# Convolving nine of sixteen slot groups straight from float32, and moving normalising and scaling between engines

**Profile.** One profiled execution on the slowest core, in us unless ns is written; L12 is line 12 of the kernel. 1 busy time (PEld: TensorE's weight loads), 2 busy tenths in 40 slices (PEclk: granted clock), 3 DMA queues, 4 the chain that ended last, 5 costly groups with the idle time before them and its releaser, 6 DMA issues.

```text
span 89.1 us, 1268 instructions; the slowest of 8 cores (86.6 to 89.1 us)
## 1 busy us (share of the span) xinstructions
PE 54.1 (61%) x316; PEld 24.6 (28%) x316; DVE 68.9 (77%) x193; ACT 54.4 (61%) x110; POOL 56.8 (64%) x131
## 2 busy tenths in 40 slices
PE   0000005219568008999898999799789999992000
PEld 0000001003011003545425533364234636560000
DVE  0217997996999999899998899399999079996500
ACT  6001385199855876877995786694866978860000
POOL 7200073066950966992889188998898888988600
PEclk9999999999999999999999999999999999999975
DMA  1979999999999820000000000000006026679995
GB/s 20 260 171 304 319 305 336 344 335 335 342 355 300 256 89 4 0 0 0 0 11 0 0 0 0 0 0 0 0 0 177 11 73 202 196 210 284 284 287 171
DMA packets 10374, 13.32 MB, mean 149 GB/s; under 512 B 384, under 2 KB 8832, under 8 KB 9728
## 3 DMA queue, kind: packets, MB, share of 16 engines
q1 hardware_dynamic: 10368, 13.26, 48.6%
HBM read 9.06 MB, written 4.19 MB: 149 GB/s over the span
## 4 chain that ended last, share of the span: by engine, by line
POOL 35%; DMA 17%; DVE 17%; issue 10%; PE 7%; SPq 5%; ACT 1%; POOLq 1%; DVEq 0%
DMA xin<-xoff 17%; POOL x L255 7%; PE ps L1044 5%; DVE in_stat L395 4%; POOL feat L312 4%; SPq L327 2%; POOL active L290 2%; DVE x L405 2%; POOL hot L798 2%; DVE g L516 2%; DVE thr L502 2%; DVE in_var L429 2%; PE ps L1060 1%; POOL hit L302 1%; POOL u L273 1%
## 5 line engine op out<-in xcount | busy, mean ns | idle before, releaser
L1044 PE MATMUL ps<-nhi,band 128*128 128x512 f16 x32 | 15.6, 488 | 24.8 <-POOL nlo L246 17.8
L246 POOL TENSOR_TENSOR nlo<-xin,nhi 128x1024 f16<-128x1024 f32 (+2 forms) x9 | 15.7, 1753 | 9.2 <-ACT nhi L898 9.2
L395 DVE BATCH_NORM_STATS2 in_stat<-xin 128x6 f32<-128x512 f32 x17 | 11.3, 693 | 6.7 <-DMA xin<-xoff 6.6
L1086 PE MATMUL ps<-h,wsb 128*128 128x384 f32 (+2 forms) x40 | 16.3, 518 | 0.0
L1044 PE MATMUL ps<-nlo,band 128*128 128x512 f16 x32 | 15.7, 490 | 0.0
L891 ACT ACTIVATE xin<-xin,norm_shift,norm_gain 128x256 f32<-128x256 f32 x27 | 14.2, 588 | 0.8 <-DVE norm_shift L458 0.7
L1044 PEld LDWEIGHTS ps<-nhi,band 128*128 128x128 f16 x32 | 3.6, 112 | 33.5 <-issue 25.9
L927 ACT ACTIVATE h<-ps 128x384 f32<-128x384 f32 (+2 forms) x20 | 9.9, 509 | 4.1 <-PE ps L1075 4.0
L410 DVE BATCH_NORM_STATS2 out_stat<-x 128x6 f32<-128x512 f32 x16 | 11.2, 697 | 0.1
L934 ACT ACTIVATE h<-ps 128x384 f32<-128x384 f32 (+2 forms) x20 | 10.0, 510 | 2.0 <-PE ps L1086 1.5
L405 DVE TENSOR_TENSOR x<-ps,x 128x512 f32<-128x512 f32 x16 | 10.8, 672 | 0.2 <-PE ps L1044 0.2
(11 more groups left out here) (84 smaller groups left out, 104.6 us busy)
## 6 DMA issues: line engine op xcount, KB each, us to landing
xin<-xoff SPq DMA_DIRECT2D x3, 1024.0 KB, 15.5
x<-x SPq DMA_DIRECT2D x2, 1024.0 KB, 20.2
out<-x SPq DMA_DIRECT2D x4, 512.0 KB, 3.9
x<-x SPq DMA_DIRECT2D x2, 768.0 KB, 18.7
out<-x SPq DMA_DIRECT2D x4, 384.0 KB, 3.4
xin<-xoff SPq DMA_DIRECT2D x1, 512.0 KB, 6.7
x<-x SPq DMA_DIRECT2D x1, 512.0 KB, 24.6
out<-x SPq DMA_DIRECT2D x2, 256.0 KB, 4.5
```

What stands on the lines that cost most here:

```text
L246: eng.tensor_tensor(nlo[:, piece, :], xin[:, piece, :], nhi[:, piece, :], ALU.subtract).then_inc(lo_ready[i], 1)
L395: in_st.count(v.bn_stats(in_stat[:, j:j + 2, :].rearrange("p w n -> p (w n)"), xin[:, j:j + 2, :].rearrange("p w c -> p c w")))
L1044: ins = pe.matmul(bank, band[:, i, :], src[:, k + i:k + i + GROUP, :], start=n == 0, stop=n == 3)
L1086: pe.matmul(ps[:, BANK_L2 + q % 2, 0:width_of(b)], w2[:, 0:MAIN], h1[:, q, 0:width_of(b)], start=True, stop=True).then_inc(l2_done, 1)
```

**Old kernel.**

| | us |
|---|---|
| median of 3 runs (range) | 90.98 (90.77 to 91.39) |
| span of the profiled execution, slowest core | 89.1 |
| spans of the 8 cores | 86.6 to 89.1 |
| busy: DVE, POOL, ACT, PE | 68.9, 56.8, 54.4, 54.1 |
| input loads end, by the bandwidth slices | about 32 |
| last matmul ends | 80.7 |

**Task.**

```python
def _L0_conv_ref(x, ind):                  # depthwise 3x3 mean
    kernel = jnp.full((C, 1, 3, 3), 1.0 / 9.0, dtype=x.dtype)
    return jax.lax.conv_general_dilated(x, kernel, window_strides=(1, 1), padding=((1, 1), (1, 1)),
                                        feature_group_count=C, ...)

def _ln_c(v, eps=1e-06):                   # over the channels of each pixel
    return (v - jnp.mean(v, axis=1, keepdims=True)) / jnp.sqrt(jnp.var(v, axis=1, keepdims=True) + eps)

x = x + _L0_conv_ref(_ln_c(x), 0)
t = _to_tokens(x)                          # pixels x 256
t = t + _L0_ffn_ref(_ln_t(t), Wa, ba, Ws, bs)
# the ffn: nibbles decoded from marks (x > 0.5) of some columns, an 80-80-80 network with two sets of
# weights for two positions, its result rounded to a one-hot code added to columns 64 to 88;
# all other columns pass through, so that they end as t + _ln_t(t)
```

**Change tried.** The first nine groups (slots 0 to 18) are convolved from the normalised f32 `xin` with an f32 band matrix `bandf`, in two matmuls in place of four. Only slots 18 to 32 are still split, in four pieces of 3, 4, 4 and 4 slots; `nhi` and `nlo` shrink to these. Normalising is now per slot, with a semaphore count per piece. The lists of all engines and of the stores are redone: scale-outs go from 12 slots on POOL, 14 on DVE and 6 on ACT to 2, 6 and 24; the low parts go from nine pieces on POOL and one on DVE to two on each.

```diff
-PIECES = tuple(piece for lo, hi in A_CHUNKS for piece in ((lo, (lo + hi + 1) // 2), ((lo + hi + 1) // 2, hi)))
+PIECES = ((0, 3),) + tuple((j, j + 2) for j in range(3, IN_SLOTS, 2))
+F32_GROUPS = 9
+SPLITS = ((18, 21), (21, 25), (25, 29), (29, 33))
+SPLIT_LO = SPLITS[0][0]
...
+        def norm(eng, j):
+            eng.wait_ge(in_gain_ready, chunk_of(j) + 1)
+            eng.tensor_scalar(xin[:, j, :], xin[:, j, :], in_stat[:, j, 1:2], norm_gain[:, j:j + 1], ALU.subtract,
+                              ALU.mult).then_inc(n_ready[piece_of(j)], 1)
...
+        def low(eng, i):
+            lo, hi = SPLITS[i]
+            own = slice(lo - SPLIT_LO, hi - SPLIT_LO)
+            wait_split_normalised(eng, i)
             eng.wait_ge(hi_ready[i], 1)
+            eng.tensor_tensor(nlo[:, own, :], xin[:, lo:hi, :], nhi[:, own, :], ALU.subtract).then_inc(lo_ready[i], 1)
...
                 if i == 2:
-                    sp.dma_start(band[:, :, :], band_d).then_inc(band_loaded, 16)
+                    sp.dma_start(bandf[:, :, :], bandf_d).then_inc(bandf_loaded, 16)
...
+                if i == 4:
+                    sp.dma_start(band[:, :, :], band_d).then_inc(band_loaded, 16)
...
             store_upper(0)
+            store_upper(3)
             store_upper(1)
+            store_upper(2)
             store_lower(1)
+            store_lower(2)
             store_lower(0)
-            store_upper(3)
-            store_upper(2)
             store_upper(4)
-            store_lower(2)
             store_lower(3)
             store_lower(4)
...
@@ gpsimd
             weights_rest()
-            low_parts(pool, 0)
-            low_parts(pool, 1)
-            low_parts(pool, 2)
             weights_last()
-            low_parts(pool, 3)
-            low_parts(pool, 4)
-            low_parts(pool, 5)
             operators(pool, fc, 0)
             features(pool, fc, 0)
-            low_parts(pool, 6)
-            low_parts(pool, 7)
+            low(pool, 0)
+            low(pool, 1)
             operators(pool, fc, 1)
             features(pool, fc, 1)
-            low_parts(pool, 8)
+            scale_out(pool, 4)
+            norm(pool, 25)
+            norm(pool, 29)
             operators(pool, fc, 2)
             features(pool, fc, 2)
-            scale_out(pool, 0)
-            scale_out(pool, 9)
-            scale_out(pool, 3)
             operators(pool, fc, 3)
             features(pool, fc, 3)
-            scale_out(pool, 2)
             operators(pool, fc, 4)
             features(pool, fc, 4)
-            scale_out(pool, 4)
             result(0)
-            scale_out(pool, 11)
             result(3)
...
@@ tensor, convolve
+                if gr < F32_GROUPS:
+                    for i in range(2):
+                        ins = pe.matmul(bank, bandf[:, i, :], xin[:, k + i:k + i + GROUP, :], start=i == 0, stop=i == 1)
+                    ins.then_inc(conv_done, 1)
+                    return
+                k -= SPLIT_LO
                 for n, (src, i) in enumerate(((nhi, 0), (nlo, 0), (nhi, 1), (nlo, 1))):
                     ins = pe.matmul(bank, band[:, i, :], src[:, k + i:k + i + GROUP, :], start=n == 0, stop=n == 3)
```

More of the change, by code:

```diff
@@ L102, in piece_of, with chunk_of, split_of @@
     return next(i for i, (lo, hi) in enumerate(PIECES) if lo <= slot < hi)
+def chunk_of(slot):
+    return next(a for a, (lo, hi) in enumerate(A_CHUNKS) if lo <= slot < hi)
+def split_of(slot):
+    return next(i for i, (lo, hi) in enumerate(SPLITS) if lo <= slot < hi)
 def groups_of(b):
@@ L203, in build @@
         n_ready = [sem(f"n_ready{i}") for i in range(len(PIECES))]
-        n_act_ready = [sem(f"n_act_ready{i}") for i in range(len(PIECES))]
-        hi_ready = [sem(f"hi_ready{i}") for i in range(len(PIECES))]
-        lo_ready = [sem(f"lo_ready{i}") for i in range(len(PIECES))]
+        hi_ready = [sem(f"hi_ready{i}") for i in range(len(SPLITS))]
+        lo_ready = [sem(f"lo_ready{i}") for i in range(len(SPLITS))]
         conv_done = sem("conv_done")
@@ L235, in wait_normalised, with wait_split_normalised, high @@
             lo, hi = PIECES[i]
[L236 to L244, removed]
+            eng.wait_ge(n_ready[i], hi - lo)
+        def wait_split_normalised(eng, i):
+            lo, hi = SPLITS[i]
+            for p in sorted({piece_of(j) for j in range(lo, hi)}):
+                wait_normalised(eng, p)
+        def norm(eng, j):
+            eng.wait_ge(in_gain_ready, chunk_of(j) + 1)
+            eng.tensor_scalar(xin[:, j, :], xin[:, j, :], in_stat[:, j, 1:2], norm_gain[:, j:j + 1], ALU.subtract,
+                              ALU.mult).then_inc(n_ready[piece_of(j)], 1)
+        def high(eng, i):
+            lo, hi = SPLITS[i]
+            wait_split_normalised(eng, i)
+            eng.tensor_copy(nhi[:, lo - SPLIT_LO:hi - SPLIT_LO, :], xin[:, lo:hi, :]).then_inc(hi_ready[i], 1)
+        def low(eng, i):
+            lo, hi = SPLITS[i]
+            own = slice(lo - SPLIT_LO, hi - SPLIT_LO)
+            wait_split_normalised(eng, i)
             eng.wait_ge(hi_ready[i], 1)
-            eng.tensor_tensor(nlo[:, piece, :], xin[:, piece, :], nhi[:, piece, :], ALU.subtract).then_inc(lo_ready[i], 1)
+            eng.tensor_tensor(nlo[:, own, :], xin[:, lo:hi, :], nhi[:, own, :], ALU.subtract).then_inc(lo_ready[i], 1)
         def scale_out(eng, gr):
@@ L391, in x_statistics @@
                         arrived.add(i)
-                if (hi - lo) % 2 and j >= hi - 3:
+                if (hi - lo) % 2 and j == hi - 2:
                     in_st.wait()
@@ L452, in in_gain @@
                 after("in_deviation", a)
-                step(v.reciprocal(norm_gain[:, cols], in_sd[:, cols]), "in_gain", a)
+                v.reciprocal(norm_gain[:, cols], in_sd[:, cols]).then_inc(in_gain_ready, 1)
             def in_shift(a):
                 cols = slice(*A_CHUNKS[a])
-                after("in_gain", a)
+                v.wait_ge(in_gain_ready, a + 1)
                 v.scalar_tensor_tensor(norm_shift[:, cols], in_stat[:, cols, 1], -1.0, norm_gain[:, cols], ALU.mult,
                                        ALU.mult).then_inc(norm_ready, 1)
[L461 to L472, removed]
             def out_variance(b):
@@ L603, in _ @@
             in_quotient(0)
-            x_statistics(1, 5)
             in_deviation(0)
+            in_variance(1)
             in_gain(0)
-            in_variance(1)
             in_root_inverse(1)
-            normalise(0)
+            in_shift(0)
             in_quotient(1)
-            in_shift(0)
             in_deviation(1)
+            norm(v, 0)
             in_gain(1)
+            norm(v, 1)
             in_shift(1)
-            normalise(3)
+            norm(v, 6)
+            norm(v, 8)
             x_statistics(2, 9)
@@ L619, in _ @@
             x_statistics(2, 15)
+            add_convolution(0)
             in_variance(2)
-            normalise(2)
             in_root_inverse(2)
+            add_convolution(1)
             in_quotient(2)
+            x1_statistics(0)
             in_deviation(2)
+            x1_statistics(1)
             in_gain(2)
-            add_convolution(0)
+            add_convolution(2)
             in_shift(2)
-            x1_statistics(0)
-            x_statistics(3, 19)
-            x_statistics(3, 17)
             x_statistics(3, 23)
             x_statistics(3, 21)
-            add_convolution(1)
+            x1_statistics(2)
+            x_statistics(3, 17)
+            x_statistics(3, 19)
+            add_convolution(3)
+            out_root_inverse(0)
+            out_variance(0)
             in_variance(3)
-            x1_statistics(1)
-            add_convolution(2)
             in_root_inverse(3)
-            x1_statistics(2)
+            out_quotient(0)
             in_quotient(3)
+            out_deviation(0)
             in_deviation(3)
-            out_variance(0)
-            out_root_inverse(0)
+            out_threshold(0)
             in_gain(3)
-            out_quotient(0)
-            x_statistics(4, 25)
-            out_deviation(0)
+            out_gain(0)
             in_shift(3)
-            x_statistics(4, 27)
-            out_threshold(0)
-            out_gain(0)
             marks(0)
-            x_statistics(4, 29)
+            add_convolution(4)
+            x1_statistics(3)
             ranks(0)
-            add_convolution(3)
-            x_statistics(4, 31)
+            add_convolution(5)
             first_marks(0)
[L657 to L661, removed]
             x1_statistics(4)
             add_convolution(6)
+            x_statistics(4, 31)
             x1_statistics(5)
-            in_quotient(4)
             x1_statistics(6)
+            x_statistics(4, 27)
+            x_statistics(4, 29)
+            x_statistics(4, 25)
             add_convolution(7)
@@ L669, in _ @@
             out_variance(1)
-            in_deviation(4)
+            in_variance(4)
             out_quotient(1)
-            in_gain(4)
+            in_root_inverse(4)
```

(151 more changed lines are left out.)

82 lines of the change are left out of this document (47 added, 35 removed).

**Effect.** Change in run time: -5.8%.

| | before | after |
|---|---|---|
| median, us (range) | 90.88 (90.33 to 91.39) | 85.42 (85.18 to 86.35) |
| ratio, 95% interval | 1 | 0.9418 (0.9372 to 0.9464) |
| profiled execution: own time / span of its slowest core, us | not given / 89.1 | 85.57 / 83.8 |
| spans of the 8 cores, us | 86.6 to 89.1 | 81.9 to 83.8 |
| busy: DVE, POOL, ACT, PE, us | 68.9, 56.8, 54.4, 54.1 | 59.6, 40.0, 57.3, 59.1 |

The account below looks back on a forecast made before the run. VectorE, POOL's low parts and features, and the closing stores were taken as bounds. Savings of 2.8, 1 and 0.7 us less 1.2 for a second VectorE low part: 91.0 - 3.3 gives 87.7 us, between 85.0 and 90.5.

Parts of the forecast that it names:

- the even price of float32: On TensorE, first nine groups: two f32 matmuls, about 0.45 us each, replace four f16 ones of 0.22 us at equal cost.
- the end: Stores after 82 us: part of the gain expected lost, upper half of chunk 3 second, behind VectorE and ScalarE scalings; unsized.
- Less contention for VectorE: Tiny VectorE steps beside POOL low parts, 1.72 and 1.48 us, fall to about 0.2 us, saving 2.8 us together.
- The third case counted: On VectorE near 12.6 us: a like stretched step beside POOL work, whose removal would add 1 us of gain.
- The marks 3.3 us earlier: VectorE's marks come about 3.3 us earlier, and POOL, freed of most scaling, makes features at once.
- The way to a slower kernel: ScalarE's 18 extra scaling slots, 10.8 us between copies, hold PE and stores back: about 92.5 us; chance of slower 0.11.

**Why the prediction was right, and which of its steps was wrong.**

The forecast was 87.7 us (85.0 to 90.5), faster by 3.3 us. The measured 85.42 us lies in the range, at its low end; the gain was 5.3 us (ratio 0.9418, 0.9372 to 0.9464). Two of its steps missed, the even price of float32 and the end, and one term of a third.

**The main cause.** The gain (5.5 us by the medians) has two parts of about equal size. With the places of the scale-outs, the end of VectorE's list and the order of the stores put back to those of before, and the rest kept, the kernel took 88.08 us: so 2.7 us of the gain come from the redone end, and 2.8 us from the front with its float32 groups (88.08 against 90.86, the kernel before measured beside it). Of the end, the order of the stores is 1.2 us (86.60 us with it alone put back); the rest, 1.5 us, is the places of the scalings together with the end of VectorE's list, which were not put back one by one.

**The front needs both halves of the change.** Float32 in the first nine groups alone, in the old lists, took 91.28 us, and the new lists with all groups from f16 parts took 90.82 us: each alone gains nothing. (The marks, comparisons that VectorE makes once for each of five chunks of slots, serve as milestones of the front.) With the new lists alone the second marks came 2.2 us later than in the kernel before, and the span behind them was 2.5 us shorter: the end's gain was there, and the front gave it back. With float32 alone the first marks were 3 us earlier and the second marks on the slowest core hardly at all (40.98 against 41.39 us). TensorE had idled 3.65 us in between, the granted clock was 0.50 (1.2 GHz), and two float32 groups took 6.45 us where another core of the same execution, at 1.00 (2.4 GHz), needed 3.67. In the kernel after no idle stretch between the f32 groups is longer than 1.07 us on any core, and the starts of the float32 records show the full clock on all eight cores from 16 to 20 us on: 0.43 us apart, 0.85 before. (The clock column reads 1.00 from 14 us; it is no evidence for the first of these records.) Two attempts to keep the clock up with float32 alone (filler matmuls in the gap: 91.15 us; the adds behind convolutions 3 and 4 moved ahead of the first marks: 91.12 us) shifted the fall to other places and gained nothing, so that it is the clock which decides between the cores is supported by comparing cores (second marks 37.7 us and span 85.8 at full clock, 41.0 and 89.4 at half), not by a run that changed the clock alone. Nor was it tested which of the front's other moves count.

**Less contention for VectorE: right, but for one term.** The forecast took 2.8 us from two tiny VectorE steps that had taken 1.72 and 1.48 us beside POOL's low parts. They are 0.17 us now. Subtractions of the same size put back on POOL, with nobody waiting for them, stretched two such steps to 1.93 and 2.05 us, ending within 0.02 us of the POOL instruction, moved the first marks by 2.75 us, and the kernel took 89.35 us, 3.9 more. So this load, and what it sets off on TensorE, can carry most of the split's price in the new lists (5.4 us, from the run with all groups from f16 parts); how much TensorE's wait for the parts adds was not measured by itself. The third case counted, near 12.6 us for 1 us, gave nothing: VectorE afterwards waited 2.41 us for the load of `xin`.

**An even price for float32: wrong as it was reasoned, and nearly true by luck.** The forecast read "128x512 f32 x4, 1.88 us" as four matmuls of 0.45 us. They are records, and a float32 matmul has two (18 in the program, 36 in the trace). At the full clock a group costs 1.73 us of TensorE against 0.87, and TensorE's busy time rose from 54.1 to 59.1 us. The Trainium skill (FP8 and Floating Point Precision, "TensorE Precision Notes") has true FP32 at 4 passes through the array; the trace agrees, with 0.86 us against an f16 matmul's 0.22. The two kernels did not run these groups at one clock, though. Before the change the f16 matmuls of the first seven groups start 0.43 us apart on the slowest core (on the others too, but for one or two groups at most), the spacing that they have on another core where the clock column reads 0.50, so a group took 1.71 us; after it all but the first two float32 groups take some 1.73 us at the full clock. TensorE was busy for 15.5 of the 26 us from 14 to 40 before and for 22.6 after, on the slowest core of each. So the front paid an even price from the third group on, because the clock rose and not because two float32 matmuls cost as much as four f16 ones. With one of the two float32 matmuls left out of each group the kernel took 84.22 us, 1.2 us less; its records then start 0.85 us apart on the slowest core until 31 us, so 1.2 us is a net figure, and what the doubled work costs at an equal clock stays open.

**The marks 3.3 us earlier: right in the middle, less at the end.** The second marks came 3.4 us earlier, the fifth only 1.9. The features behind them came 3.5 us earlier all the same, since POOL no longer scales groups between them.

**The end: the term that was missing.** The forecast expected part of the gain to be lost in the stores, the upper half of chunk 3 being second in the queue. It was the other way round, and that is why the sum came out 2 us short: the end gave 2.7 us where it had been counted as nothing or a loss, the front 2.8 where it had been counted as 3.3. The scalings that POOL and VectorE did from 57 to 79 us are now done by ScalarE between its copies from 35 us on (24 slots, 13.1 us, no idle before them). One store leaves at 39.6 us and seven of ten before 74 us (two before the change). The DMA engines are 99% busy from 68 to 76 us, where they were 44%, and the last three stores find a short queue: the span ends 2.9 us after the last result, 5.0 before the change.

**The way to a slower kernel did not come.** ScalarE has no idle time from 46 to 54 us (8.00 of 8 us busy), yet its copies do not hold TensorE for long: its own idle time before the copies of layer 1 fell from 4.1 us to 0.2, that is, the scalings fill waits that were there. TensorE is 8.00 of 8 us busy from 62 to 70 us.

**What to carry to other kernels.**

Take the time of a matmul from the distance of its starts and count records against the matmuls of the source, since one float32 matmul can be two records; the same distances also say at which clock each of two kernels ran, which decides what their matmuls cost. Before moving load off an engine, look which other engine's tiny steps end together with its long ones: that is where the time comes back. And when two halves of a change each measure zero, run them together before dropping either, and look whether one stage gained what another lost: a shorter chain may only pay once the orders of the engines leave no hole in front of TensorE, and work put between an engine's waits is nearly free and lets stores leave early that would otherwise start late.

**What the runs showed of the hardware that was not expected.**

- The clock of TensorE differs between cores of one execution with the same program. With float32 alone, five cores idled 3.3 to 3.9 us ahead of convolution 5; from 30 to 36 us it then read 0.50 on one of them, 0.72 on three and 1.00 on one. On the three others it had fallen earlier, between 23 and 30 us, and was back. The two times for eight float32 records were 6.45 us at 0.50 and 3.67 us at 1.00.
- Filling one idle stretch did not remove the fall: with filler matmuls behind convolution 4, seven of eight cores showed it between 23 and 30 us.
- The clock column can read full while matmuls are slow: on the slowest core of the kernel before it reads 1.00 to the last matmul, but f16 matmuls of 512 columns start 0.43 us apart until 37.6 us and 0.22 us apart after. In the kernel after it reads 1.00 from 14 us on, but float32 records start 0.85 us apart until 19.3 us and 0.43 us apart after.
- Less work on TensorE can mean a lower clock: with half of the float32 matmuls left out, four records took 3.75 us where eight had taken 3.67. TensorE had idled 2.06 us between groups there, against 1.07 at most in the full kernel.
